# Cross attention 1 normalised late on premultiplied keys, FP4 rows on m - x, residuals through PE

## The edit

It changes what is computed where, and with it all four order tables:

- Loads: on SP's queue x (group 0), constants, small, then value and output weights `w0b`, `par`, the FP4 weights, `wdir`, mask, and only then the broadcast rows. On ACT's queue context 0, key and query weights `w0` (128 KB, before 256 with all four), context 1, x (group 1).
- Attention 0's residual: POOL's `a_xb` as before, then `a_r` on PE multiplies it by the identity into PSUM, and `a_o` adds the projection, whose weights are premultiplied by tanh(g). `n2` reads its statistics from PSUM. ACT copies the sum to `xr` (`f_r`) and writes `xn2` = m - x (`f_z`). FP4 then works on m - x without `rstd`; its last scale is multiplied by `rstd` and -1 (step 6). `x2` and `a_x` are gone. FP4's small scaling of the reciprocal is folded into the product (step 3).
- EPS for norms 2 and 3 is added on POOL ahead of the power (`r2.0`, `r2.1`, `r3.0`, `r3.1`).
- FP4 layer's residual: `f_r` on PE into the bank of `f_dn`, `wdT` premultiplied by tanh(g), ACT copies the sum out (`f_x`).
- Cross attention 1: queries aren't projected. `c_m` on PE multiplies the keys by the centred transposed query weights (`wq1c`) into `kM`, and by the query bias into `bkf`; both are off x's path. `c_xT` turns x itself (`xh`), `c_s` multiplies by `kM`, and `rstd` comes in with the mask in DVE's first two steps. `keep`, `fill` and the products in `bkf` are made on POOL (`mask`, `c_f`). ACT's exponential subtracts the minimum and sums (`accum_out`); the sum's reciprocal is applied at the end in `c_x`, in two pieces. `pbd` is gone: each batch's 64x64 block is turned and used alone, and `v1s` is 64x512 with tanh(g) in it.
- Self attention: value bias folded into the output bias (`fb_s`, in `w_t.2` and `scaled.4`), `s_v` a copy on ACT, one `hT` quarter on POOL, residual by identity product `s_b`, `n5` reads PSUM, `s_y` is gone.
- Gating bias by a one-row matmul.
- `IDLE` holds 108 idle turns, before 242.

```diff
-                sp.dma_start(small[:], small_in).then_inc(ld_small, 16)
                 sp.dma_start(const[:], consts).then_inc(ld_const, 16)
...
+                sp.dma_start(small[:], small_in).then_inc(ld_small, 16)
+                sp.dma_start(w0T[:, WV0:WO0 + 1], w0b).then_inc(ld_w0b, 16)
+                sp.dma_start(par[:], par_in).then_inc(ld_par, 16)
+                sp.dma_start(wraw[:], ffn).then_inc(ld_ffn, 16)
...
-                act.dma_start(w0T[:], w0).then_inc(ld_w0, 16)
                 act.dma_start(cT[:, 0], ctxT[:, 0:N]).then_inc(ld_c[0], 16)
+                act.dma_start(w0T[:, WK0:WQ0 + 1], w0).then_inc(ld_w0, 16)
...
-                act.dma_start(wraw[:], ffn).then_inc(ld_ffn, 16)
+                for g in range(1, G):
+                    act.dma_start(xin[:, g], x_v[:, g * T:(g + 1) * T, :]).then_inc(ld_x[g], 16)
...
+                def mask(g, k):
+
+                    if k == 0:
+                        pl.wait_ge(ld_m, 16)
+                        last = pl.tensor_scalar(fill[:, g], msk[:, g], 1.0, 1.0e9 * float(P) ** -0.5, ALU.is_equal, ALU.mult)
+                    else:
+                        after(pl, "GpSimd", "mask", g, 0)
+                        last = pl.tensor_scalar(keep[:, g], fill[:, g], 1.0, None, ALU.is_lt)
+                    last.then_inc(done["GpSimd"][g], 1)
...
+                def s_k(g, j):
+                    after(pl, "ScalarE", "s_k", g, 0)
+                    pl.tensor_scalar(hT[:, g, :, j, :], kT4[:, g].rearrange("p (b s) -> p b s", s=S),
+                                     headmask[:, j:j + 1], None, ALU.mult).then_inc(done["GpSimd"][g], 1)
...
+                def f_z(g, t):
+
+                    after(act, "VectorE", "n2", g, 1)
+                    copy(g, xn2[:, g, t], bank(g, 2, P * t, P), ACT.Identity, scale=-1.0, bias=mv[:, 1, g, t, 0:1])
...
+                    copy(g, sc1[:, g, t], sc1[:, g, t], ACT.Exp, scale=-1.0, bias=mx1[:, g, t:t + 1],
+                         accum_out=sm1[:, g, t:t + 1])
...
+                def s_v(g, h):
+                    after(act, "TensorE", "s_v", g)
+                    half = slice(64 * h, 64 * h + 64)
+                    copy(g, spread(vz[:, g], h), ps[g][half, 2 * BANK:2 * BANK + N]
+                         .rearrange("p (b c q d) -> p b c q d", b=TB, q=2, d=HD))
...
+                    elif step == 6:
+
+                        after(ve, "VectorE", name, g, 2)
+                        after(ve, "GpSimd", "r2", g, 1)
...
+                        last = ve.scalar_tensor_tensor(out=by_block(a), in0=by_block(a), scalar=2.0 ** -23 - 1.0,
+                                                       in1=rep(r, 2, BLK), op0=ALU.mult, op1=ALU.mult)
...
+                        after(ve, "TensorE", "c_s", g)
+                        after(ve, "GpSimd", "mask", g, 1)
+                        after(ve, "GpSimd", "r3", g, 1)
+                        last = ve.scalar_tensor_tensor(out=sc1[:, g, k], in0=bank(g, 2, S * k, S),
+                                                       scalar=rstd[:, 2, g, k:k + 1], in1=keep[:, g, k],
+                                                       op0=ALU.mult, op1=ALU.mult)
...
+                def c_m(g, k):
+
+                    after(pe, "ScalarE", "c_k", g)
+                    after(pe, "ScalarE", "ready", WEIGHTS, 1)
+                    after(pe, "ScalarE", "ready", WEIGHTS, 4)
...
+                    mm(bank(g, 1), wq1c[:], k1T[:, g])
...
+                def a_r(g, k):
+
+                    after(pe, "GpSimd", "a_xb", g)
+                    after(pe, "ScalarE", "a_s", g, 1)
+                    end(g, mm(bank(g, 2), ident, flat(xr[:, g]), True, False))
```

More of the change, by code:

```diff
@@ L237, in scaled @@
                         after(pl, "ScalarE", "gates", WEIGHTS)
+                    if k == 4:
+                        after(pl, "ScalarE", "w_t", WEIGHTS, 2)
+                        pl.tensor_tensor(fb_s[:], fb_s[:], row("fbo"), ALU.add).then_inc(done["GpSimd"][WEIGHTS], 1)
+                        return
                     source, dst, gate = (("bo0", bo_s, 0), ("bv1", bv1_s, 1), ("ln2_g", ln2g_s, 3),
@@ L248, in c_xb @@
                 def c_xb(g, k):
-                    after(pl, "VectorE", "f_x", g)
+                    after(pl, "ScalarE", "f_x", g, T - 1)
                     after(pl, "GpSimd", "scaled", WEIGHTS, 1)
@@ L427, in g_e @@
                 def g_e(g, k):
-                    after(act, "VectorE", "g_l", g, 2)
+                    after(act, "VectorE", "g_l", g, 1)
                     copy(g, pe_[:, g], lg[:, g], ACT.Exp)
@@ L653, in c_s @@
                     end(g, last)
                 def c_p(g, k):
-                    if k == 0:
-                        after(ve, "ScalarE", "c_e", g)
-                        end(g, ve.tensor_reduce(sm1[:, g], sc1[:, g], AX.X, ALU.add))
-                    elif k == 1:
-                        after(ve, "VectorE", "c_p", g, 0)
-                        end(g, ve.reciprocal(rc1[:, g], sm1[:, g]))
-                    else:
-                        after(ve, "VectorE", "c_p", g, 1)
-                        after(ve, "GpSimd", "cleared", WEIGHTS, 1)
-                        for b in range(2):
-                            half = slice(64 * b, 64 * b + 64)
-                            last = ve.tensor_tensor(pbd[half, g, :, 64 * b:64 * b + 64], sc1[half, g],
-                                                    rep(rc1[half, g], 2, S), ALU.mult)
-                        end(g, last)
@@ L679, in s_k @@
                     heads(g, kT4, j)
-                def s_v(g, h):
-                    after(ve, "TensorE", "s_v", g)
-                    half = slice(64 * h, 64 * h + 64)
-                    end(g, ve.tensor_tensor(spread(vz[:, g], h),
-                                            ps[g][half, 2 * BANK:2 * BANK + N]
-                                            .rearrange("p (b c q d) -> p b c q d", b=TB, q=2, d=HD),
-                                            rep(par[half, 1].rearrange("p (c q d) -> p c q d", q=2, d=HD), 1, TB), ALU.add))
                 def by_head(g, t):
@@ L980, in f_hT, with f_r @@
                     end(g, last)
+                def f_r(g, t):
+                    after(pe, "ScalarE", "f_r", g)
+                    after(pe, "VectorE", "f_u", g, 2 * t + 1)
+                    end(g, mm(bank(g, (1, 3)[t], 0, P), ident, xr[:, g, t], True, False))
                 def f_dn(g, t):
@@ L1002, in c_s @@
                             tok = slice((2 * t + b) * S, (2 * t + b + 1) * S)
-                            last = mm(ps[g][64 * b:64 * b + 64, BANK + S * t:BANK + S * t + S], q1T[:, g, tok], k1T[:, g, tok])
+                            last = mm(ps[g][64 * b:64 * b + 64, 2 * BANK + S * t:2 * BANK + S * t + S], xT3[:, g, tok], kM[:, g, tok])
                     end(g, last)
                 def c_pT(g, k):
-                    after(pe, "VectorE", "c_p", g, 2)
-                    turned(g, bank(g, 1), pbd)
+                    for t in range(T):
+                        after(pe, "ScalarE", "c_e", g, t)
+                        last = pe.transpose(ps[g][0:S, P * t:P * t + P], sc1[:, g, t, :], ident)
+                    end(g, last)
                 def c_av(g, k):
@@ L1072, in s_av @@
                     if t == 0:
-                        after(pe, "VectorE", "s_v", g, 1)
+                        after(pe, "ScalarE", "s_v", g, 1)
                     for b in range(2):
@@ L1100, in g_l @@
                     pe.wait_ge(ld_gate, 16)
+                    pe.wait_ge(ld_rows, 16)
+                    after(pe, "GpSimd", "cleared", WEIGHTS, 1)
                     for t in range(T):
-                        last = mm(bank(g, 2, E * t, E), xmT[:, g, P * t:P * t + P], gw_s[:])
+                        mm(bank(g, 2, E * t, E), ones[0:1, :], rows[0:1, R_GB:R_GB + E], True, False)
+                        last = mm(bank(g, 2, E * t, E), xmT[:, g, P * t:P * t + P], gw_s[:], False, True)
                     end(g, last)
```

495 lines of the change are left out of this document (270 added, 225 removed).

## The program it belongs to

```python
x = x + tanh(g_xattn[0]) * L0_xattn(layernorm(x), ctx)      # 16 heads of 8; q, k normed per head; attn = scores^2
x = x + tanh(g_ffn[0])   * L0_ffn(layernorm(x))             # silu(x Wg) * (x Wu), then Wd; all operands FP4
x = x + tanh(g_xattn[1]) * L1_xattn(layernorm(x), ctx, mask)  # one head of 128, masked softmax
x = x + tanh(g_ffn[1])   * L1_ffn(x)                        # 16-head self attention, norm, top-2 of 8 experts, norm
# FP4: per block of 16: scale = max|x| / 6; x / scale rounded to the grid 0, .5, 1, 1.5, 2, 3, 4, 6; times scale
# L1_xattn: pq = Q Wq + bq; pk = K Wk + bk; pv = V Wv + bv
#   scores = pq pk^T, -1e9 where mask == 1, softmax(scores / sqrt(128)) pv
```

## Baseline

| | |
|---|---|
| median of 3 runs | 133.18 us (132.9 to 142.98) |
| the profiled execution's own time | 132.7 us |
| its span, slowest core (core 7) | 130.6 us |
| spans of the 8 cores | 128.7 to 130.6 us |
| mean granted TensorE clock by core | 0.940 to 0.972 |
| matmuls on zeros, of all matmul instructions | 242 of 1203 |

### Its profile

One profiled execution on the slowest core, in us unless ns is written; L12 is line 12 of the kernel. 1 busy time (PEld: TensorE's weight loads), 2 busy tenths in 40 slices (PEclk: granted clock), 3 DMA queues, 4 the chain that ended last, 5 costly groups with the idle time before them and its releaser, 6 DMA issues.

```text
span 130.6 us, 3091 instructions; the slowest of 8 cores (128.7 to 130.6 us)
## 1 busy us (share of the span) xinstructions
PE 115.6 (88%) x1203; PEld 89.5 (69%) x1203; DVE 95.1 (73%) x300; ACT 55.3 (42%) x126; POOL 26.0 (20%) x35
## 2 busy tenths in 40 slices
PE   6567569999899998999999989989999999999930
PEld 4255437686568885688666767675879989889820
DVE  0213999169999898799789996869996638196572
ACT  1235162914282324353531872156496335525500
POOL 4020499724000204002034002600000020002011
PEclk9999955599999999999999999999999999999996
DMA  2999930000000000000000000000000000000101
GB/s 70 201 319 360 349 146 5 5 0 3 3 5 5 0 0 0 0 0 5 3 0 0 5 0 0 5 0 0 0 0 5 0 0 5 0 0 3 36 4 40
DMA packets 3261, 5.16 MB, mean 39 GB/s; under 512 B 936, under 2 KB 2480, under 8 KB 2992
## 3 DMA queue, kind: packets, MB, share of 16 engines
...
q10 hardware_dynamic: 576, 1.10, 2.9%
...
## 4 chain that ended last, share of the span: by engine, by line
issue 51%; DVE 13%; POOL 13%; PE 13%; DMA 7%; SPq 1%; POOLq 0%; DVEq 0%
PE ps L820 11%; DMA xin<-in_x 7%; POOL rstd L229 4%; POOL wraw L222 3%; POOL xr L246 2%; DVE mx L694 2%; DVE xn L482 2%; PE ps L827 1%; DVE st L467 1%; DVE A L698 1%; POOL ln2g_s L240 1%; DVE sm L704 1%; DVE mv L474 1%; POOL vz L215 1%; DVE xh L628 1%
## 5 line engine op out<-in xcount | busy, mean ns | idle before, releaser
L820 PE MATMUL ps<-zeros 128*128 128x256 bf16 x242 | 35.4, 288 | 1.1 <-POOL zeros L207 1.1
L820 PEld LDWEIGHTS ps<-zeros 128*128 128x128 bf16 x242 | 24.2, 103 | 6.4 <-issue 1.3
L229 POOL TENSOR_TENSOR rstd<-mv,mhalf 128x2 f32<-128x2 f32 x12 | 8.7, 727 | 84.5 <-DVE mv L474 84.4
L281 ACT ACTIVATE PT<-ps,small 128x256 f32<-128x256 f32 x32 | 13.4, 470 | 11.2 <-PE ps L820 11.0
L820 PE MATMUL ps<-xmT,w_s 128*128 128x256 f32 x64 | 17.0, 385 | 0.0
L820 PEld LDWEIGHTS ps<-w_s,PT 128*128 128x128 f32 x128 | 15.9, 192 | 1.4 <-ACT wT L281 0.7
L820 PE MATMUL ps<-w_s,PT 128*128 128x128 f32 x128 | 16.6, 277 | 0.2
L820 PEld LDWEIGHTS ps<-xmT,w_s 128*128 128x128 f32 x64 | 10.8, 191 | 1.3 <-issue 0.4
L783 DVE SCALAR_TENSOR_TENSOR acc<-ps,wgt,acc 128x128 f32<-128x128 f32 x28 | 8.4, 344 | 3.8 <-PE ps L820 3.7
L820 PE MATMUL ps<-hT,kT 32*64 32x128 f32 x128 | 6.1, 336 | 3.6 <-DVE hT L572 2.4
L820 PEld LDWEIGHTS ps<-hT,kT 32*64 32x64 f32 x128 | 4.0, 161 | 5.7 <-issue 3.1
...
## 6 DMA issues: line engine op xcount, KB each, us to landing
...
```

The source lines that it names most:

```text
L229: pl.tensor_tensor(rstd[:, i - 1, g], mv[:, i - 1, g, :, 1], mhalf[:], ALU.pow)\
L281: act.activation(dst, source, f, **kw).then_inc(done["ScalarE"][g], 1)
L820: return pe.matmul(o, l, r, start=start, stop=stop)
```

## A guess before measuring

DVE was taken to bound 36.05 to 82.69 us, PE the experts, a chain the start. 132.7 - 3.05 - 6.6 - 0.9 + 1.0 + 0.5 = 123.65, as a median 124.1; forecast 124.0 (121 to 127), range 118.5 to 129.5.

## On the chip

The edit saved 5.8% of the run time.

The changed kernel takes 125.03 us (median of 4 executions, 123.96 to 126.12), the one before, timed beside it, 133.04 (131.62 to 142.98): a ratio of 0.942, 95% interval 0.924 to 0.959. The forecast was 124.0. The profiled execution took 125.16, with a span of 123.4 on its slowest core (core 1) and 121.0 to 122.4 on the other seven. Some executions fall in a slower state: medians and ranges here take in all of them, ratios only the fast ones, of which `e2_wq_first` had one in four and so no ratio.

What follows compares the result with a forecast made beforehand.

Steps and rivals of the forecast that it cites:

- terms 2 to 4: First f_u to group 1's x4: DVE work removed -6.6, DVE idle -0.9, POOL holding DVE +1.0 us.
- Term 1: Start, up to the first f_u: earlier second half of x and shorter chain bring f_u to 33.0; -3.05 us.
- To `th` it isn't DVE that counts but ACT: End of the start: 19 ACT instructions from f_z to th, mean 0.37, take 7.1 us; f_u at 33.0.
- Terms 2 and 4: First f_u to x4: net 7.55 us of DVE work removed, counted at 0.88 for overlap, -6.6; POOL holds +1.0.
- Term 4: First f_u to x4: about 12 added POOL instructions each hold DVE half a microsecond, one time in six; +1.0, bounds 0 and 8.4.
- term 3: First f_u to x4: DVE idle falls from 5.16 to 4.3 us, despite a new 1.0 wait behind n3; -0.9.
- Term 5: PE-bound experts: one identity product and four bias rows at most 0.27 each come in, three idle turns go; +0.5, bounds 0 and 1.5.
- `n5` now stands behind `x4`: even: Between x4 and the experts: the s_y add leaves the path, n5 moves behind x4; no net cost.
- Early start: Start: x lands once DVE is free, hT isn't held, POOL doesn't hold DVE; 120.7 us, chance 0.13.
- Chains: First f_u to x4: more passes through ACT and POOL return half the removed DVE work as idle; 128.3 us, chance 0.15.
- Locks: First f_u to x4: each of 12 POOL instructions holds DVE for its whole 0.7 us; 131.5 us, chance 0.08.
- Clock: Experts: with fewer idle turns PE's clock falls to the 1.2 GHz level; 136 us or more, chance 0.04.

Runs made afterwards that it cites:

- e2_wq_first: Changed kernel with POOL's second pass over wraw ahead of the clearing of vz, one xr sum and one row scaling; 128.83 us, no ratio.
- e1_loads_back: Changed kernel with the loads in the order and on the queues of the kernel before; 126.83 us, 0.960 of the kernel before.
- e3_pool_mid: Changed kernel plus twelve unused POOL instructions of 128x256, ten of which ran between first f_u and x4; 125.52 us, 0.949 of the kernel before.
- e1_dve_mid: Changed kernel plus twelve unused DVE instructions of 128x256 between first f_u and group 1's x4; 127.88 us, 0.965 of the kernel before.
- e3_eps_dve: Changed kernel with the EPS steps of norms 2 and 3 back from POOL to DVE; 124.88 us, 0.942 of the kernel before.
- e3_gate_bias_dve: Changed kernel with the gating bias as one DVE add per group instead of four one-row PE products; 123.05 us, 0.930 of the kernel before.
- e2_no_idle: Changed kernel without 91 of its 108 idle turns, only the seventeen ahead of the first matmul kept; 134.15 us, 1.012 of the kernel before.

## Looking back

### Why the forecast held, step by step

The total came out 1.0 above the forecast, inside its range. By the medians over the cores the stages moved by -2.6, -7.6 and +2.1; the forecast had -3.05, -6.5 (terms 2 to 4) and +0.5. The stretch gained 1.1 more than forecast, the start 0.5 and the tail 1.6 less: errors of opposite sign cancel in good part, and that is luck.

- **Term 1, the start (-3.05; measured -1.8 on the profiled slowest core, -2.6 on the median core).** The steps to the scores were near: second half of x at 8.68 (forecast 8.5), `xn` by 11.06 (10.8), scores at 16.06 (16.8), one `hT` held to the end of POOL's pass (1.60 instead of 0.35). On core 0 `oT` came at 22.83 (23.7), `xax` at 25.27 (26.0) and `f_u` at 32.5 (33.0). `e1_loads_back` confirms the cause. The step that failed is "To `th` it isn't DVE that counts but ACT". From 24 to 32 us ACT was busy 6.55 of 8 us on core 0 and PE 7.40: it is PE's list, with the weight transposes, `c_k`, `c_v` and the premultiplied keys ahead of `f_xT`, that ends last. On core 1, DVE's last two steps of FP4 on x, and then PE's rows up to the first `f_xT`:

```profile
28.92 0.29 DVE L647 TENSOR_TENSOR xn<-xn,xsc 128x128 f32<-128x128 f32 x1
...
29.66 0.29 DVE L647 TENSOR_TENSOR xn<-xn,xsc 128x128 f32<-128x128 f32 x1
```

```profile
29.90 0.60 PE L892 MATMUL ps<-k1T,wq1c 128*128 128x256 f32 x2
30.42 0.45 PE L892 MATMUL ps<-k1T,bqx 128*64 128x64 f32 x8
...
31.40 0.33 PE L1067 MATMUL ps<-const,xn 128*128 128x128 f32 x1
```

x is ready at 29.21 us and is turned at 31.40; on core 0 it is 28.78 and 29.68. The change itself put these products there: before, `f_xT` followed the three weight transposes and one short stage of attention 0; now `c_k`, `c_v` and `c_m` of group 0 stand between and behind the transposes. Their data are off x's path, but their place on PE is not. On core 0 the ACT sum came out all the same (7.3 us from `xax` to `f_u`, forecast 7.0): the right size from the wrong engine, which is luck. So POOL's second pass, which opens that list, and the clock in it count. That the clock could fall a second time, between 26 and 30 us, was in no case of the forecast; it cost core 1 about 1.2 us against core 0, and the kernel's time is core 1's.
- **Terms 2 and 4, DVE's work (-6.6 and +1.0).** DVE's busy time fell by 7.0, against 5.6 for both. Term 4 was too large. POOL had nine instructions more in the stretch (19 instead of 10), not twelve. DVE steps that are longer beside POOL than others of their form show a hold. Before, they are 0.73 for 0.33, 0.68 for 0.17 and 0.50 for 0.33, about 1.1 us; now 0.93 for 0.52 twice, 0.60 for 0.29 and 0.49 for 0.35, about 1.3 us. So the change added some 0.2 us of holds where the forecast had 1.0, and `e3_pool_mid` prices ten more POOL instructions at 0.5. By that estimate the removed work took 7.2 us off, so the 7.55 counted nearly in full, not at 0.88. These two errors, some 0.8 and 0.6, make up the 1.1 that the stretch gained beyond the forecast, less the 0.3 that term 3 fell short. The split is an estimate from rows; no run measured the two terms apart. Added steps that nothing waits for (`e1_dve_mid`) cost 0.39 of their length, so a price for work that is put in is not one for work that is taken out; why they differ stays open.
- **Term 3, DVE's idle time (-0.9).** -0.57. The new wait behind `n3` was 1.07 (forecast 1.0), and `e3_eps_dve` shows that it is no loss against the older form.
- **Term 5, TensorE-bound part (+0.5, bounds 0 and 1.5).** +2.1, beyond the upper bound. Two steps failed. The price of at most 0.27 for each of four bias rows forgot that each product is two passes: eight rows for the gating bias, and 1.3 us by `e3_gate_bias_dve`. And "`n5` now stands behind `x4`: even" wasn't even. POOL's power for `n5` began 0.72 us behind `x4` before, its statistics being done ahead of `x4`; now they follow it. DVE, then POOL, before and after:

```profile
82.52 0.25 DVE L471 BATCH_NORM_AGGREGATE mv<-st 128x2 f32<-128x6 f32 x2
82.69 0.57 DVE L482 TENSOR_SCALAR src<-xs,mv,rstd 128x128 f32<-128x128 f32 x2
...
83.41 0.72 POOL L229 TENSOR_TENSOR rstd<-mv,mhalf 128x2 f32<-128x2 f32 x1 [1.02 <-DVE mv L474]
```

```profile
73.33 0.60 DVE L587 TENSOR_SCALAR src<-xs,mv,rstd 128x128 f32<-128x128 f32 x2
74.08 0.49 DVE L572 BATCH_NORM_STATS2 st<-ps 128x6 f32<-128x128 f32 x2
...
75.14 0.69 POOL L250 TENSOR_TENSOR rstd<-mv,mhalf 128x2 f32<-128x2 f32 x1 [1.84 <-DVE mv L579]
```

The distance from `x4` to that power grew from 0.72 to 1.81 us, and `xm`, which the experts wait for, came 1.05 us later behind `x4` with it. The two come to 2.4, so some 0.3 was gained elsewhere in the tail. Read from these rows, not tried: `n5` ahead of `x4` was not among the runs, so that it would give back this 1 us stays argued.
- **The rivals.** Early start: x landed as forecast, not earlier, and one `hT` was held. Chains: idle fell instead of growing. Locks: excluded by `e3_pool_mid` (0.05 us for each POOL instruction, not 0.7). Clock: the experts stayed at full clock; the danger is real where the turns go (`e2_no_idle`), and in the start, at a smaller price than the rival had.
